# Cross-attention on one core: stack rows in two strips of 64, products of the maxima in pairs

## The chip, the cores and the metric

The kernel runs on one core of a Trainium2 chip. The metric is device time in microseconds (us) of one execution. Engines are named as in the profile: PE is TensorE (PEld its weight loads), DVE is VectorE, ACT is ScalarE, POOL is GpSimd, SP is SyncE, which issues the DMA transfers. SBUF is the working memory with 128 partitions (rows); PSUM has eight banks of 128 x 512 float32 into which PE writes.

## What is computed

A decoder layer over x (16 batches, 256 tokens, 128 features), in three blocks, each followed by a residual and a layer norm: a selective state space block, cross-attention to a context of 16 x 1601 x 64, and a mixture of eight experts. The change lies in the cross-attention:

```python
HEADS, D_K = 16, 8
qh = (q @ Wq + bq).reshape(B, LQ, HEADS, D_K).transpose(0, 2, 1, 3)
kh = (k @ Wk + bk).reshape(B, LKV, HEADS, D_K).transpose(0, 2, 1, 3)
vh = (v @ Wv + bv).reshape(B, LKV, HEADS, D_K).transpose(0, 2, 1, 3)
scores = einsum('bhqd,bhkd->bhqk', qh, kh) / sqrt(D_K)
attn = softmax(scores, axis=-1)
out = einsum('bhqk,bhkd->bhqd', attn, vh)
concat(out) @ Wo + bo
```

B is 16, LQ 256, LKV 1601. The softmax subtracts the largest score of each row.

## The kernel before, in words

Three stages follow each other: the state space stage, the attention stage (`attention_stage`) and the experts. The attention stage has an opening part for the first batch and then a loop over the 16 batches, one copy of it on each engine; the engines meet through semaphores only.

The sixteen heads are four groups g of four heads; a group's keys and queries are 32 rows (4 heads x 8). For float32 accuracy at the fast float32r rate each number is split in a high and a low part, and a product is the sum of three: high by high, low by high, high by low. The three are stacked: `stack[:, g, :]` holds in rows 0 to 95 three blocks of 32 rows, the 1601 columns of the keys, and behind them the 256 of the queries. `fill_stack` (L1078) copies them there with four DMAs per group, which SP issues. `spread_q` on POOL (L1171) makes `qblk[:, g, head, :]` from the query columns: for each head the rows of the other heads are zeroed, by a product with the 0/1 mask `own`. So one product over the 96 rows gives the scores of one head. The mask is built once, before the loop.

The maximum of each score row must be known before the exponentials. So PE computes all scores twice. First come the "units" (`unit`, L1276; the product is L1285): a unit is the product of one head, one tile of 128 queries and one of four quarters of the keys (400 or 402 columns), into one of three PSUM banks of `ps_m`. DVE reduces it to its maximum per query (`reduce`, L1465) and after the 32 units of a group takes the negated maximum over all (L1468), which PE transposes (the round "max") and a DMA copies into row 96 of `qblk` (`SR` is 96). Row 96 of `stack` is 1 for the keys. Then come the score products over 97 rows (L1328), with keys on the output partitions, two heads (512 columns) at a time, into the three banks of `ps_s`: they give score minus maximum. ACT takes the exponential into `pT` (L1416). `attend` (L1297) multiplies by the values: four heads with 32 output partitions each into `ps_o`, two steps later.

A batch has 52 steps (4 groups x 13 tiles of keys), two score products in each, and the loop takes two steps in a turn (26 turns): four score products with one unit behind each, a round if `ROUNDS` names one for the even step, the products of `attend` for two steps, the units that remain, a round for the odd step. The rounds are the projections and transpositions for the next batch and the normalisation of this one, into the bank `ps_x`. How many units a turn gets, 3 to 6, is worked out by `units_at` from `COST`, the columns of each step; 128 units make a batch. They run ahead: the first `AHEAD` = 45 units are done before the loop, so that a loop iteration does the units 45 and up, the last ones for the next batch. `todo[:4]` on DVE are reduced before the even round's result is drained.

A unit waits for a credit, `released(b, BUNITS, w - AHEAD)`: the unit three before it must be reduced, since there are three banks (for the first two units of an iteration one less may be open, as 128 is not a multiple of 3 and `m_buf` starts again). DVE waits for the count of `units`.

## Time and profile before

| | us |
|---|---|
| median of three runs | 2363.7 |
| lowest, highest | 2359.18, 2363.87 |
| the profiled execution | 2357.95 |
| its span, first to last instruction | 2355.2 |
| PE busy in it | 1984.0 (84%) |
| DVE busy | 1770.1 (75%) |
| ACT busy | 1307.8 (56%) |
| POOL busy | 862.4 (37%) |

The durations below come from the profiled execution. In the slice rows of the page the span is cut in 40 equal parts of 58.9 us; a digit is the busy share in tenths. The recorded length of a product includes its way through the array, so successive products overlap and the distance between two starts is what each takes. A row of the timeline may merge several instructions of one line; "x4" tells how many, and the time is then from the first start to the last end. The granted clock is 1.00 for 2.4 GHz and 0.50 for 1.2 GHz.

### The profile page before, as it was taken

How to read it: one execution, taken by the hardware profiler on the slowest of the kernel's cores; microseconds unless marked ns; L12 is line 12 of the kernel's file. 1: busy time of each engine (PE TensorE's matmuls, PEld its weight loads, DVE VectorE, ACT ScalarE, POOL GpSimd, SP SyncE). 2: the span in 40 equal slices, each digit the busy share in tenths (PEclk: the TensorE clock that was granted, in tenths of full speed). 3: DMA queues.
4: the chain of work that ended last, by engine and by line, in shares of the span. 5: the costliest groups of instructions: out<-in, count | busy, mean ns of one | idle time of the engine just before them, and what ended most of it. 6: DMA issues, size and time to landing. Idle time of an engine off the chain costs nothing. (4 is left out here: it accounts for less than half of the span.)

```text
span 2355.2 us, 48800 instructions
## 1 busy us (share of the span) xinstructions
PE 1984.0 (84%) x13818; PEld 1371.0 (58%) x13819; DVE 1770.1 (75%) x3589; ACT 1307.8 (56%) x2625; POOL 862.4 (37%) x1296
## 2 busy tenths in 40 slices
PE   3665666648999999999999999999999999609990
PEld 2554545535666666666666666666666666406660
DVE  6999999987777777777777777777777777632225
ACT  3544444422666666666666666666666666402331
POOL 4555555554223323323333242333234233250005
PEclk8778787765999999999999999999999999858995
DMA  7000000002112112111111022021121112210112
GB/s 157 1 1 0 0 0 1 1 14 56 35 30 49 31 31 43 37 31 36 41 32 38 21 47 44 19 49 31 31 49 31 31 37 43 62 42 24 29 29 75
DMA packets 93142, 80.01 MB, mean 34 GB/s; under 512 B 61349, under 2 KB 83502, under 8 KB 93102
## 3 DMA queue, kind: packets, MB, share of 16 engines
q1 hardware_dynamic: 91054, 75.35, 14.8%
q0 software_dynamic: 2048, 4.20, 0.6%
q8 instruction: 17, 0.28, 0.1%
q14 instruction: 23, 0.19, 0.0%
HBM read 21.37 MB, written 9.31 MB: 13 GB/s over the span
## 5 line engine op out<-in xcount | busy, mean ns | idle before, releaser
L1465 DVE TENSOR_REDUCE mx<-ps_m 128x1 f32<-128x400 f32 (+1 forms) x2093 | 1072.6, 567 | 337.5 <-PE ps_m L1285 336.3
L1416 ACT ACTIVATE pT<-ps_s 128x512 f32<-128x512 f32 (+1 forms) x1664 | 862.4, 601 | 326.9 <-PE ps_s L1328 288.8
L1285 PE MATMUL ps_m<-stack,qblk 96*128 96x400 f32 (+1 forms) x2093 | 764.9, 374 | 9.2 <-issue 4.5
L1328 PE MATMUL ps_s<-qblk,stack 97*128 97x512 f32 (+1 forms) x1664 | 687.6, 413 | 12.6 <-ACT pT L1416 12.3
L1285 PEld LDWEIGHTS ps_m<-stack,qblk 96*128 96x128 f32 x2093 | 395.5, 191 | 200.1 <-DVE mx L1465 151.3
L1297 PE MATMUL ps_o<-pT,V 128*32 128x256 f32 (+1 forms) x6672 | 447.0, 385 | 0.0
L1328 PEld LDWEIGHTS ps_s<-qblk,stack 97*128 97x128 f32 (+1 forms) x1664 | 308.6, 185 | 128.3 <-ACT pT L1416 70.7
L1171 POOL TENSOR_TENSOR qblk<-stack,own 96x1024 fp32r<-96x1024 f32 x68 | 128.9, 1895 | 567.2 <-DMA stack<-parts 343.3
L1297 PEld LDWEIGHTS ps_o<-pT,V 128*32 128x32 f32 (+1 forms) x6672 | 174.2, 109 | 159.6 <-ACT pT L1416 57.9
L294 POOL TENSOR_TENSOR dB<-du,b_sb 128x1024 f32<-128x1024 f32 x56 | 172.8, 3085 | 74.4 <-ACT b_sb L492 65.7
L1164 POOL TENSOR_TENSOR parts<-kq,unit_col 128x1601 fp32r<-128x1601 f32 (+1 forms) x32 | 55.4, 1732 | 392.1 <-ACT kq L1368 390.8
L1181 POOL TENSOR_TENSOR V<-vn,bv 128x32 f32<-128x32 f32 (+1 forms) x884 | 189.0, 252 | 10.6 <-POOL qblk L1171 5.3
L365 PE MATMUL ps_y<-hC,ident 128*128 128x256 f32 x512 | 169.1, 493 | 10.9 <-DVE y L694 5.8
L772 DVE TENSOR_TENSOR_SCAN h<-dA,dB 128x1024 f32<-128x1024 f32 x64 | 172.0, 2688 | 0.8 <-ACT dA L499 0.7
L365 PEld LDWEIGHTS ps_y<-hC,ident 128*128 128x128 f32 x512 | 126.3, 256 | 39.4 <-DVE y L694 7.3
L304 POOL TENSOR_TENSOR hC<-h,c_sb 128x1024 f32<-128x1024 f32 x32 | 85.3, 2665 | 145.7 <-DVE h L772 83.0
L358 PE MATMUL ps_c<-bc,pick 128*128 128x256 f32 x256 | 53.2, 338 | 85.7 <-DVE hC L781 76.7
L499 ACT ACTIVATE dA<-delta,a_neg 128x255 f32<-128x255 f32 x256 | 108.5, 498 | 20.4 <-DVE h L772 14.8
L1899 DVE TENSOR_TENSOR act_<-sg,e_ps_h 128x512 f32<-128x512 f32 x39 | 26.8, 688 | 108.9 <-ACT sg L1797 108.9
L1698 POOL DMA_INDIRECT Y<-y_slots,slot x32 | 30.6, 956 | 202.4 <-DMA y_slots<-yt 192.9
L358 PEld LDWEIGHTS ps_c<-bc,pick 128*128 128x128 f32 x256 | 41.8, 227 | 95.9 <-DVE hC L781 85.4
L492 ACT ACTIVATE b_sb<-ps_b 128x1024 f32<-128x1024 f32 x64 | 64.9, 1014 | 49.3 <-PE ps_b L358 49.2
(286 smaller groups left out, 2079.7 us busy)
## 6 DMA issues: line engine op xcount, KB each, us to landing
stack<-parts SPq DMA_DIRECT2D x136, 232.1 KB, 3.4
stack<-parts SPq DMA_DIRECT2D x68, 200.1 KB, 2.7
keys<-in_ctx_dram SPq DMA_DIRECT2D x18, 384.0 KB
w<-in_L_ffn_w_dram SPq DMA_DIRECT2D x8, 512.0 KB, 6.7
xt<-x_slots SPq DMA_DIRECT2D x42, 64.0 KB, 1.8
x_slots<-zero SPq DMA_DIRECT2D x4, 624.0 KB, 11.0
y_slots<-yt SPq DMA_DIRECT2D x39, 64.0 KB, 1.5
stack<-parts SPq DMA_DIRECT2D x68, 32.0 KB, 2.3
```

The source lines that it names most:

```text
L294: pool.tensor_tensor(out=dB[:, c % 2, :, :], in0=du[:, :].unsqueeze(1).to_broadcast([P, CH, L]), in1=b_sb[:, c % 2, :, :], op=ALU.mult).th ...
L358: last = pe.matmul(ps[:, n, :], pick[:, c * CH + n, :], bc[:, par, s, :], start=True, stop=True)
L365: last = pe.matmul(ps_y[:, 0:L], ident[:, :], hC[:, hc_buf(c), n, :], start=(c == 0 and n == 0), stop=(c == NCH - 1 and n == CH - 1))
L499: last = act.activation(dA[:, c % 2, n, 1:], delta[:, 1:], ACT.Exp, scale=a_neg[:, k:k + 1])
L772: dve.tensor_tensor_scan(flat(h[:, c % 2, :, :]), flat(dA[:, c % 2, :, :]), flat(dB[:, c % 2, :, :]), 0.0, ALU.mult, ALU.add).then_inc(S[" ...
L1171: pool.tensor_tensor(out=qblk[0:SR, g, :, :], in0=stack[0:SR, g, LK:].bitcast(F32).unsqueeze(1).to_broadcast([SR, HG, L]), in1=own[:, :, : ...
L1181: pool.tensor_tensor(out=V[0:p, t, heads, 0:DK], in0=vn[0:p, t, cols].rearrange("p (h d) -> p h d", d=DK), in1=b_v[0:p], op=ALU.add).then_ ...
L1285: pe.matmul(ps_m[:, m_buf(w), 0:cols], qblk[0:SR, g, head, P * tile:P * tile + P], stack[0:SR, g, k0:k0 + cols], start=True, stop=True).th ...
L1297: last = pe.matmul(ps_o[32 * h:32 * h + 32, g % 2, :], V[0:r, kt, HG * g + h, :], pT[0:r, s % (2 * PAIRED), h, :], start=(kt == 0), stop=( ...
L1328: pe.matmul(ps_s[0:r, half % 3, :, :], stack[0:SR + 1, g, P * kt:P * kt + r], qblk[0:SR + 1, g, 2 * i:2 * i + 2, :], start=True, stop=True ...
L1416: act.activation(pT[0:r, step % (2 * PAIRED), 2 * i:2 * i + 2, :], ps_s[0:r, half % 3, :, :], ACT.Exp, scale=DK ** -0.5).then_inc(S["exps" ...
L1465: dve.reduce_max(mx[:, par, u // 4, quarter:quarter + 1], ps_m[:, m_buf(w), 0:QUARTER[quarter][1]], AX.X).then_inc(S["reduced"], 1)
```

## The change

The rows of `stack` and `qblk` are laid out in two strips that begin at row 0 and at row 64. A strip holds the three blocks for two heads, 3 x 16 = 48 rows; rows 48 to 63 are zero; `SR` becomes 112, and the row of ones and of negated maxima is row 112. A score product runs over rows 0 to 112. A unit runs over the 48 rows of its strip, and units come in pairs: `units(w, b)` issues unit w of strip 0 and unit w + 1 of strip 1 one behind the other, with one wait for the credit of the second, into two banks. A pair stands behind the first score product of each step (`i == 0`), the rest behind the products of `attend`. DVE waits once for both and reduces them one after the other. `fill_stack` issues eight DMAs of 16 rows per group. Before the loop POOL zeroes rows 32 to 63 of the stack, SP waits for that before the first fill, and POOL builds the new mask from `own3`, with two selections and two additions. `AHEAD` becomes 46, an even number.

```diff
--- before.py
+++ after.py
@@ -914,11 +914,12 @@
 STEPS = G4 * KT
 UNITS = 32
 BUNITS = G4 * UNITS
-AHEAD = UNITS + 13
+AHEAD = UNITS + 14
 
 QUARTER = [(0, 400), (400, 400), (800, 400), (LK - 402, 402)]
 KCH = [(c * 512, min(512, LK - c * 512)) for c in range(4)]
-SR = 3 * 32
+STRIP, SROWS = 64, 48
+SR = STRIP + SROWS
 
 
 FIRST_ROUNDS = ([("ctx", c) for c in range(4)] + [("x", 0)] + [("k", c) for c in range(4)] + [("q", 0)]
@@ -961,9 +962,19 @@
     return due
 
 
-def units_at(s):
-
-    return [AHEAD + v for v in range(BUNITS * sum(COST[:s]) // sum(COST), BUNITS * sum(COST[:s + 1]) // sum(COST))]
+def units_at(t):
+
+
+    upto = lambda n: BUNITS // 2 * sum(COST[:n]) // sum(COST)
+    return [AHEAD + v for v in range(2 * upto(2 * t), 2 * upto(2 * t + 2))]
+
+
+def unit_of(w):
+
+
+    u = w % UNITS
+    strip, v = u % 2, u // 2
+    return w // UNITS % G4, strip, 2 * strip + v // 8, v // 4 % 2, v % 4
 
 
 def attention_stage(nc, a, X, ident, pre):
...
...
@@ -1078,11 +1090,13 @@
             def fill_stack(n, g):
 
                 stack_w = stack[:, :, :].bitcast(F32)
-                rows = slice(32 * g, 32 * g + 32)
-                sp.dma_start(stack_w[0:32, g, 0:LK], k_hi[rows, :].bitcast(F32)).then_inc(stack_in[g], 16)
-                sp.dma_start(stack_w[0:32, g, LK:], q_hi[rows, :].bitcast(F32)).then_inc(stack_in[g], 16)
-                sp.dma_start(stack_w[32:64, g, :], parts[rows, 0:LK + L].bitcast(F32)).then_inc(stack_in[g], 16)
-                sp.dma_start(stack_w[64:96, g, :], parts[rows, LK + L:].bitcast(F32)).then_inc(stack_in[g], 16)
+                for strip in range(2):
+                    rows = slice(32 * g + 16 * strip, 32 * g + 16 * strip + 16)
+                    first, second, third = (slice(STRIP * strip + 16 * n, STRIP * strip + 16 * n + 16) for n in range(3))
+                    sp.dma_start(stack_w[first, g, 0:LK], k_hi[rows, :].bitcast(F32)).then_inc(stack_in[g], 16)
+                    sp.dma_start(stack_w[first, g, LK:], q_hi[rows, :].bitcast(F32)).then_inc(stack_in[g], 16)
+                    sp.dma_start(stack_w[second, g, :], parts[rows, 0:LK + L].bitcast(F32)).then_inc(stack_in[g], 16)
+                    sp.dma_start(stack_w[third, g, :], parts[rows, LK + L:].bitcast(F32)).then_inc(stack_in[g], 16)
 
             def fill_row(rounds, g):
 
@@ -1093,6 +1107,7 @@
             sp.wait_ge(S["keys2_ready"], 4)
             load_keys(1)
             sp.wait_ge(S["parts_ready"], 4)
+            sp.wait_ge(S["gap_done"], 1)
             for g in range(G4):
                 fill_stack(0, g)
             fill_row(first_round("max", 0), 0)
@@ -1114,22 +1129,28 @@
                 sp.wait_ge(S["scores"], b * HALVES + 8 * KT)
                 fill_stack(b + 1, 3)
             for g in range(G4):
-                sp.wait_ge(stack_in[g], 64 * (NB + 1))
+                sp.wait_ge(stack_in[g], 128 * (NB + 1))
             sp.wait_ge(S["row_in"], 16 * (G4 * NB + 1))
             sp.wait_ge(S["keys_in"], 32 * (NB + 2))
 
         @block.gpsimd
         def _(pool):
-            pool.memset(own[:, :, :], 0.0).then_inc(S["own_done"], 1)
+            pool.memset(stack[32:STRIP, :, :].bitcast(F32), 0.0).then_inc(S["gap_done"], 1)
+            pool.wait_ge(S["gap_done"], 1)
+            pool.memset(own3[:, :, :, :], 0.0).then_inc(S["own_done"], 1)
             pool.wait_ge(S["own_done"], 1)
-            for part in range(3):
-                v = own[32 * part:32 * part + 32, :, 0]
-                pool.affine_select(out=v, in_=v, compare_op=ALU.is_gt, fill=1.0, base=0,
-                                   pattern=[[DK, HG]], channel_multiplier=-1).then_inc(S["own_done"], 1)
-                pool.wait_ge(S["own_done"], 2 + 2 * part)
-                pool.affine_select(out=v, in_=v, compare_op=ALU.is_gt, fill=0.0, base=DK,
-                                   pattern=[[DK, HG]], channel_multiplier=-1).then_inc(S["own_done"], 1)
-                pool.wait_ge(S["own_done"], 3 + 2 * part)
+            starts = [[STRIP, 2], [DK, 2], [16, 3]]
+            pool.affine_select(out=own3[:, :, :, :], in_=own3[:, :, :, :], compare_op=ALU.is_gt, fill=1.0, base=0,
+                               pattern=starts, channel_multiplier=-1).then_inc(S["own_done"], 1)
+            pool.wait_ge(S["own_done"], 2)
+            pool.affine_select(out=own3[:, :, :, :], in_=own3[:, :, :, :], compare_op=ALU.is_gt, fill=0.0, base=DK,
+                               pattern=starts, channel_multiplier=-1).then_inc(S["own_done"], 1)
+            pool.wait_ge(S["own_done"], 3)
+            third = own3[:, :, :, :].rearrange("p s h n -> p (s h) n")
+            pool.tensor_tensor(out=own[:, :, :], in0=third[:, :, 0:1], in1=third[:, :, 1:2], op=ALU.add).then_inc(S["own_done"], 1)
+            pool.wait_ge(S["own_done"], 4)
+            pool.tensor_tensor(out=own[:, :, :], in0=own[:, :, :], in1=third[:, :, 2:3], op=ALU.add).then_inc(S["own_done"], 1)
+            pool.wait_ge(S["own_done"], 5)
             pool.wait_ge(S["small_done"], 1)
 
             def copy_x(n, count):
@@ -1187,7 +1208,7 @@
             pool.wait_ge(S["set_done"], 1)
             pool.wait_ge(S["bank_free"], first_round("v", 3))
             for g in range(G4):
-                pool.wait_ge(stack_in[g], 64)
+                pool.wait_ge(stack_in[g], 128)
                 spread_q(g, g + 1)
                 spread_v(g, KT * (g + 1))
             with nc.Fori(0, NB, engines=[mybir.EngineType.Pool], hint_back_edge=True) as b:
@@ -1195,7 +1216,7 @@
                 copy_x((b + 1) % NB, b * 2 + 2)
                 split_keys(b + 1)
                 for g in range(G4):
-                    pool.wait_ge(stack_in[g], b * 64 + 64)
+                    pool.wait_ge(stack_in[g], b * 128 + 128)
                 pool.wait_ge(S["bank_free"], round_of(b, "k", 3))
                 split(b * 4 + 4)
                 pool.wait_ge(S["bank_free"], round_of(b, "v", 3))
@@ -1205,7 +1226,7 @@
                         pool.wait_ge(S["bank_full"], round_of(b, "x", 0))
                         pool.wait_ge(S["ln_steps"], b * LN_STEPS + LN_STEPS)
                         copy_x(b - 1, b * 2 + 3)
-                    pool.wait_ge(stack_in[g], b * 64 + 128)
+                    pool.wait_ge(stack_in[g], b * 128 + 256)
                     pool.wait_ge(S["scores"], b * HALVES + 2 * KT * (g + 1))
                     spread_q(g, b * 4 + g + 5)
                     pool.wait_ge(S["pv"], pv_done(b, KT * g + KT - 1))
@@ -1273,17 +1294,17 @@
                         last = pe.matmul(bank[:, D * t:D * t + D], ccT[:, P * t:P * t + P], wo[:, :], start=True, stop=True)
                 last.then_inc(S["bank_full"], 1)
 
-            def unit(w, b):
-
-                g, u = w // UNITS % G4, w % UNITS
-                head, tile, quarter = u // 8, u // 4 % 2, u % 4
-                k0, cols = QUARTER[quarter]
-                if u == 0:
+            def units(w, b):
+
+                if w % UNITS == 0:
                     pe.wait_ge(S["qblk_ready"], b * G4 + w // UNITS + 1)
-
-                pe.wait_ge(S["reduced"], w + 1 if w < AHEAD else released(b, BUNITS, w - AHEAD) + AHEAD)
-                pe.matmul(ps_m[:, m_buf(w), 0:cols], qblk[0:SR, g, head, P * tile:P * tile + P], stack[0:SR, g, k0:k0 + cols],
-                          start=True, stop=True).then_inc(S["units"], 1)
+                pe.wait_ge(S["reduced"], w + 2 if w < AHEAD else released(b, BUNITS, w + 1 - AHEAD) + AHEAD)
+                for v in (w, w + 1):
+                    g, strip, head, tile, quarter = unit_of(v)
+                    rows = slice(STRIP * strip, STRIP * strip + SROWS)
+                    k0, cols = QUARTER[quarter]
+                    pe.matmul(ps_m[:, m_buf(v), 0:cols], qblk[rows, g, head, P * tile:P * tile + P], stack[rows, g, k0:k0 + cols],
+                              start=True, stop=True).then_inc(S["units"], 1)
 
             def attend(b, g, kt):
 
@@ -1301,8 +1322,8 @@
             for kind, n in FIRST_ROUNDS[:-1]:
                 bank_round(kind, n, first_round(kind, n), None)
             pe.wait_ge(S["set_done"], 1)
-            for w in range(AHEAD):
-                unit(w, 0)
+            for w in range(0, AHEAD, 2):
+                units(w, 0)
                 if w == UNITS:
                     bank_round("max", 0, first_round("max", 0), None)
             pe.wait_ge(S["v_ready"], 4 * KT)
@@ -1317,7 +1338,7 @@
 
             with nc.Fori(0, NB, engines=[mybir.EngineType.PE], hint_back_edge=True) as b:
                 for t in range(STEPS // 2):
-                    todo = units_at(2 * t) + units_at(2 * t + 1)
+                    todo = units_at(t)
                     for half in range(4 * t, 4 * t + 4):
                         step, i = half // 2, half % 2
                         g, kt = step // KT, step % KT
@@ -1327,16 +1348,17 @@
                         pe.wait_ge(S["exps"], released(b, HALVES, half))
                         pe.matmul(ps_s[0:r, half % 3, :, :], stack[0:SR + 1, g, P * kt:P * kt + r],
                                   qblk[0:SR + 1, g, 2 * i:2 * i + 2, :], start=True, stop=True).then_inc(S["scores"], 1)
-                        if todo:
-                            unit(todo.pop(0), b)
+                        if todo and i == 0:
+                            units(todo[0], b)
+                            todo = todo[2:]
                     pair_rounds(2 * t, b)
                     for step in attended(t):
                         if step < 0:
                             attend(b - 1, G4 - 1, KT + step)
                         else:
                             attend(b, step // KT, step % KT)
-                    for w in todo:
-                        unit(w, b)
+                    for w in todo[::2]:
+                        units(w, b)
                     pair_rounds(2 * t + 1, b)
             for step in attended(0):
                 attend(NB - 1, G4 - 1, KT + step)
@@ -1440,7 +1462,7 @@
             dve.wait_ge(S["zero_done"], 1)
             dve.memset(V[:, :, :, DK:DK + 1], 1.0)
             for g in range(G4):
-                dve.memset(stack[SR:SR + 1, g, 0:LK].bitcast(F32), 1.0)
+                dve.memset(stack[96:SR + 1, g, 0:LK].bitcast(F32), 1.0)
             dve.sem_inc(S["reduced"], CREDIT3)
             dve.memset(pT[:, :, :, :].rearrange("p a h l -> p (a h l)"), 1.0)
             dve.memset(cc[:, :, :, :], 1.0).then_inc(S["set_done"], 1)
@@ -1460,9 +1482,10 @@
             def reduce(w, b):
 
                 par, u = w // UNITS % 2, w % UNITS
-                quarter = u % 4
-                dve.wait_ge(S["units"], b * BUNITS + w + 1)
-                dve.reduce_max(mx[:, par, u // 4, quarter:quarter + 1], ps_m[:, m_buf(w), 0:QUARTER[quarter][1]], AX.X).then_inc(S["reduced"], 1)
+                g, strip, head, tile, quarter = unit_of(w)
+                if strip == 0:
+                    dve.wait_ge(S["units"], b * BUNITS + w + 2)
+                dve.reduce_max(mx[:, par, 2 * head + tile, quarter:quarter + 1], ps_m[:, m_buf(w), 0:QUARTER[quarter][1]], AX.X).then_inc(S["reduced"], 1)
                 if u == UNITS - 1:
                     dve.wait_ge(S["reduced"], b * BUNITS + w + 1 + CREDIT3)
                     dve.tensor_reduce(out=neg[:, par, :], in_=mx[:, par, :, :], op=ALU.max, axis=AX.X, negate=True).then_inc(S["neg_ready"], 1)
@@ -1529,7 +1552,7 @@
 
             for w in range(AHEAD):
                 reduce(w, 0)
-                if w == UNITS:
+                if w == UNITS + 1:
                     drain("max", 0, first_round("max", 0), None)
             def pair_drain(s, b):
 
@@ -1539,7 +1562,7 @@
 
             with nc.Fori(0, NB, engines=[mybir.EngineType.DVE], hint_back_edge=True) as b:
                 for t in range(STEPS // 2):
-                    todo = units_at(2 * t) + units_at(2 * t + 1)
+                    todo = units_at(t)
                     for w in todo[:4]:
                         reduce(w, b)
                     pair_drain(2 * t, b)
```

## Rows read from the trace of the kernel before

**Rows 1.** The page, parts 1 and 2: busy us (share) xinstructions; tenths in 40 slices.

```profile
PE 1984.0 (84%) x13818; PEld 1371.0 (58%) x13819; DVE 1770.1 (75%) x3589; ACT 1307.8 (56%) x2625; POOL 862.4 (37%) x1296
...
PE   3665666648999999999999999999999999609990
```

**Rows 2.** Stretches: us, busy of PE, PEld, DVE, ACT, POOL, PE clock, DMA, GB/s.

```profile
1200.00:1700.00 500.00, 493.58 (x3962) 331.99 (x3961) 385.91 (x891) 341.96 (x692) 168.80 (x363) 1.00 0.17 35
```

**Rows 3.** View of the tile neg, 1100 to 1300 us: duration min/median/max, starts.

```profile
L1468 DVE TENSOR_REDUCE neg<-mx x9: 185/186/186, 1115.5 to 1297.9; 128x8 f32<-128x32 f32 x9
```

**Rows 4.** Timeline of PE in one turn: start, us, engine, line, operation, tiles, form.

```profile
1206.64 0.39 PE L1328 MATMUL ps_s<-qblk,stack 97*128 97x512 f32 x1
1206.88 0.35 PE L1285 MATMUL ps_m<-stack,qblk 96*128 96x400 f32 x1
1207.15 1.07 PE L1297 MATMUL ps_o<-pT,V 128*32 128x256 f32 x16
...
1208.49 0.35 PE L1285 MATMUL ps_m<-stack,qblk 96*128 96x402 f32 x1
1208.68 0.39 PE L1328 MATMUL ps_s<-qblk,stack 97*128 97x512 f32 x1
```

**Rows 5.** Timeline of PE and its weight loads in the expert stage.

```profile
2203.99 0.40 PE L1741 MATMUL e_ps_h<-w,x_hi 128*128 x1
2204.31 0.49 PE L1738 MATMUL e_ps_h<-b,two 2*128 x1
2204.73 0.50 PE L1741 MATMUL e_ps_h<-w_hi,x_hi 128*128 x1
2205.07 0.40 PE L1741 MATMUL e_ps_h<-w_hi,x_lo 128*128 x1
2205.31 0.40 PE L1741 MATMUL e_ps_h<-w,x_hi 128*128 x1
...
2204.73 0.19 PEld L1741 LDWEIGHTS e_ps_h<-w_hi,x_hi 128*128 128x128 f32 x1 [0.24 <-issue]
2204.84 0.19 PEld L1741 LDWEIGHTS e_ps_h<-w_hi,x_lo 128*128 128x128 f32 x1
```

**Rows 6.** Weight loads of ps_o: the timeline, and the group of all in 700:2000.

```profile
1204.35 0.13 PEld L1297 LDWEIGHTS ps_o<-pT,V 128*32 128x32 f32 x4
...
L1297 PEld LDWEIGHTS ps_o<-pT,V 128*32 128x32 f32 x5456 | 142.3, 109 | 126.4 <-ACT pT L1416 41.4 <-issue 21.0 <-POOL V L1181 2.4
```

**Rows 7.** Timeline around a PE product that waited for DVE, and a later run of reductions.

```profile
1203.11 1.04 DVE L1465 TENSOR_REDUCE mx<-ps_m 128x1 f32<-128x400 f32 x2
...
1203.74 0.44 PE L1285 MATMUL ps_m<-stack,qblk 96*128 96x400 f32 x1
...
1208.88 2.02 DVE L1465 TENSOR_REDUCE mx<-ps_m 128x1 f32<-128x402 f32 x4 [0.55 <-PE ps_m L1285]
```

**Rows 8.** Before the loop: stretch, products, POOL; and a memset of the first stage.

```profile
517.00:574.00 57.00, 36.14 (x105) 23.99 (x105) 43.32 (x72) 8.28 (x15) 28.82 (x73) 0.50 0.33 72
...
550.65 16.07 PE L1285 MATMUL ps_m<-stack,qblk 96*128 96x400 f32 x33 [4.52 <-issue]
...
574.69 0.54 PE L1285 MATMUL ps_m<-stack,qblk 96*128 96x400 f32 x1
...
527.57 1.84 POOL L1150 TENSOR_TENSOR keys<-keys,unit_col 128x768 fp32r<-128x768 f32 x2 [8.07 <-DMA keys<-in_ctx_dram]
...
548.65 1.89 POOL L1171 TENSOR_TENSOR qblk<-stack,own 96x1024 fp32r<-96x1024 f32 x1 [16.28 <-DMA stack<-parts]
...
L268 POOL MEMSET pick<- 128x4096 f32 x1 | 3.5, 3517 | 0.1
```

**Rows 9.** Timeline of SP, POOL and PE while the next batch's stack is filled.

```profile
1170.27 0.56 SPq L1082 DMA_DIRECT2D stack<-parts  x1
...
1175.76 1.89 POOL L1171 TENSOR_TENSOR qblk<-stack,own 96x1024 fp32r<-96x1024 f32 x1 [7.15 <-DMA stack<-parts]
...
1186.49 0.38 PE L1241 MATMUL ps_x<-ident,xs 128*128 128x128 f32 x2
```

More of the change, by code:

```diff
@@ L1000, in attention_stage @@
         own = sb("own", [SR, HG, 1])
+        own3 = sb("own3", [SR, 2, 2, 3])
         unit_col = sb("unit_col", [P, 1])
@@ L1025, in attention_stage @@
         ps_x = pb("ps_x", [P, 512])
-        names = ("w_in w_split keys2_ready first_split zero_done small_done set_done own_done scores exps pv "
+        names = ("w_in w_split keys2_ready first_split zero_done small_done set_done own_done gap_done scores exps pv "
                  "units reduced neg_ready bank_full bank_free row_in "
```

## The prediction

> **What bounds the kernel now.** I read the page first [rows 1]: TensorE (PE) is busy for 84% of the span, and in the slices from 11 to 37 its digit is 9. That is the attention stage. The view by stretches [rows 2] shows what stands behind the digit: in 500 us of this stage PE is busy for 493.6, VectorE (DVE) for 385.9, ScalarE for 342.0, and the granted clock is 1.00, the 2.4 GHz level. PE alone has no room. How long one batch takes comes from the negated maxima, of which a batch has four: nine in a row stand between 1115.5 and 1297.9 us, so eight intervals are 182.4 us and a batch is 91.2 us [rows 3]. Sixteen batches are 1459 us of the span of 2355.
>
> Then the timeline of PE, instruction by instruction [rows 4]. Between a score product (ps_s, 512 columns) and the product of a maximum behind it (ps_m, 400 columns) lie 0.23 us, and from that to the next score product 0.19; the recorded lengths (0.39 and 0.34 us) overlap, so start to start is what counts. At the 2.4 GHz level 512 columns are 0.213 us and 400 are 0.167: within such a run PE streams nearly without a gap. The gaps stand elsewhere, around the 16 products into ps_o. From the ps_m at 1206.88 to the one at 1208.49 pass 1.61 us. Taken off are 0.19 for the first product, 0.23 for the score product and 0.85 for the sixteen (two heads' halves of 256 columns in two passes count 0.213 us for each four that run together): 0.34 us are left for going to ps_o and coming back. The weights of ps_o occupy 32 columns of the array each, those of the others 128.
>
> **What the change does to PE.** A product of a maximum contracts over 96 rows now and over 48 then, in rows 0 to 47 or 64 to 111; the two of a pair may run together. So 128 products of 0.19 us become 64 slots of 0.19 us: 64 x 0.19 = 12.2 us less per batch, 195 us in all. That is the whole gain, if nothing else happens.
>
> Against it stands what a product over few rows costs between products over many. The trace has one: in the expert stage the bias product contracts over 2 rows and stands between products over 128, all of 512 columns [rows 5]. Products over 128 rows follow each other at 0.24 us (2205.07 to 2205.31). From 2203.99 to 2205.07 there are three slots, one being the product over 2 rows: 1.08 us in place of 0.72, so 0.36 us for going there and back. It is the same price as for ps_o (0.34). The rows show both halves: the next product's start is late by some 0.08 us each way, and its weights are no longer loaded in advance (the load and the product stand at the same start, 2204.73, and the product's record is 0.49 to 0.50 us long instead of 0.40), 0.10 us. So 0.18 each way, 0.35 for both. A score product over 97 rows and one over 96 pay nothing; one over 48 rows isn't in this trace. Its bounds are 0 (if 48 rows were treated like 96) and 0.36 us (like 2 rows). I take 0.35, since the product over 2 rows and the 32-column products, each a part of the array, both pay it.
>
> The Trainium skill says the same in "TensorEngine Tiling (Array Packing)", Key Properties: changing the tiling mode, and not only the tile, drains the engine. By that rule a contraction over 48 rows is the 64-row mode and each pair between score products pays twice. This is the rule that speaks against the change, and the product over 2 rows agrees with it (0.36 us); with the rule PE loses, without it the 12.2 us per batch are a gain.
>
> Where the pairs stand follows from COST and the new units_at. I counted them over the 26 turns of the loop (a turn is two steps: four score products, then the products into ps_o). 51 pairs stand between two score products, two in each turn but the first. 13 stand behind ps_o. A pair in the middle takes 0.19 + 0.35 = 0.54 us where two products took 0.38: +0.16, x 51 = **8.2 us per batch**. A pair behind ps_o shares the way back that is paid already and adds one way to the next product, 0.18, against the 0.19 saved: **0**.
>
> The second product's weights: if they load beside the first's, nothing is added. The four loads for four tiles of ps_o, 109 ns each, fit together into 0.13 us [rows 6], so they overlap. For two row tiles the bounds are 0 and 0.11 us, the distance of two full loads (2204.73 and 2204.84 [rows 5]). I take 0, nearest to the tile loads, and keep 64 x 0.1 x 16 = 102 us for the upper end.
>
> **The hand-off to VectorE.** The pair waits for a credit for its second product, and the banks remain three. So pair k+1 starts only when the first product of pair k has been reduced, and the reduction starts only when both of the pair are done. From the rows [rows 4, 7]: product start to reduction start 0.39 us (1208.49 to 1208.88), reduction 0.55 (two take 1.04 and four take 2.02, so a pace of 0.49 and 0.55 for the last), its end to the waiting PE 0.08 (1203.66 to 1203.74), the weights not loaded ahead 0.10 (0.44 against 0.35). That is 1.12 us from pair to pair. Today one product has three banks for this chain, 0.37 us each, below the pace of 0.42 at which PE comes, and it is hidden. PE's own way from the first pair of a turn to the second is 0.19 + 0.35 + 2 x 0.23 = 1.00: 0.12 late, in 25 turns, **3.0 us**. From a pair behind ps_o to the first of the next turn it is 0.19 + 0.23 + 0.35 = 0.77: 0.35 late. Of 13 such places 6 have a round (projection or transposition) in between that covers it; 6 pay 0.35, and the last one of the batch needs both reductions, since the last pair and the first of the next batch have the same two banks: 0.35 + 0.49 = 0.84. Together 2.1 + 0.84 = **2.9 us**. What is queued behind a waiting pair on PE is the score product, and behind this ScalarE, which has 30% to spare [rows 2].
>
> Per batch 8.2 + 3.0 + 2.9 = 14.1 us; x 16 = 226 us.
>
> **Before the loop.** The 45 products are paced by the reductions: 33 in 16.07 us, 0.49 each, at granted clock 0.50, the 1.2 GHz level [rows 8]. As 23 pairs the chain is product 0.54 (the record at 574.69) + 0.04 to the reduction + 0.55 + 0.08 + some 0.15 for the weights (between the 0.10 of the upper level and twice that) = 1.36 us per pair against 0.98: + 9 us once. SyncE issues eight copies per group where it issued four, 0.56 us each [rows 9]: group 0 of the first batch, for which GpSimd already waits (at 548.65 after 16.28 us idle [rows 8]), comes 2.5 us later. Together **11.5 us**. The memset of the gap, 7428 columns on GpSimd at the 3.5 us per 4096 of the pick0 memset, is 6.4 us; it ends about 525 us and GpSimd waits until 527.57 for the keys anyway: 0, and the excess over 2 us if it is slower.
>
> **Parts that cost nothing in the loop.** Each group's copies are issued 2.5 us longer. GpSimd's spread of group 0 begins at 1175.76 and lasts 1.9 us, and the products that need it come in the turn that ends with the round at 1186.49 and is a good 3 us long (91.2 / 26 = 3.5): 5 us of cover for 2.5 [rows 9]. Without the cover it is 2.5 x 16 = 40 us. Groups 1 to 3 have 32 products more. The row copies queued behind on SyncE are two to nine steps away. Spreading over 112 partitions and a score product over 113 rows have the same columns as before. DVE's memset from row 96 has the same columns.
>
> **Sum.** The profiled execution took 2357.95 us (span 2355.2; 2.75 around it), 0.25% below the median of 2363.7. 2358 + 226 + 11.5 = **2595 us**, +10%.
>
> **Rivals.**
> (a) The two products of a pair don't run together, so the change doesn't do what it says. For it: no row shows two row tiles side by side. Against: four column tiles do so in ps_o. Price 64 x 0.17 x 16 = 174 us: 2770.
> (b) No mode change for 48 rows. Against it the product over 2 rows. PE saves 12.2 us per batch, but the hand-off of 1.12 us stands against an own way of 0.65 (0.19 + 0.46) in 25 turns, 11.8 us, and of 0.42 behind ps_o, 6 x 0.70 + 1.19 = 5.4: +5.0 per batch, 80 in all: with the start 2450.
> (c) The other side: no mode change, and the reduction is never late, so that the 195 us are really won: 2358 - 195 + 11 = 2174. For it, DVE has 23% idle time. The point from which it decides is the hand-off h: the delays 25 x (h - 0.65) + 7 x (h - 0.42) + 0.49 and the start's 0.7 per batch eat the 12.2 us unless h is below 0.94 us; the rows give 1.12, piece by piece.
> (d) The clock. Without the rounds PE streams 104 x 0.213 + 128 x 0.167 + 26 x 0.85 = 66 of the 91 us of a batch today, and then 55 of 105. Before the loop the rows show the lower level while it streams 0.33 of every 0.49 us [rows 8]. If the stage stayed at 1.2 GHz, some 55 us more per batch: 2595 + 880, about 3480. Against it: the turns of the loop reach the upper level today with the gaps around ps_o, and the expert stage is at the upper level's pace (0.24 us for 512 columns) with two such gaps in each round [rows 5].
>
> **How the numbers follow.** Forecast 0.69, with its own range 2500 to 2710 (without the hand-off's 5.9 us per batch 2500, with separate weight loads 2697). (a) 0.12, (b) 0.09, (c) 0.04, (d) 0.04, and 0.02 for cases around no change. The range from 2440 to 2760 takes in the forecast and (b), and the part of (a) where only some of the 0.17 is paid; left out are (c), (d) and the rest of (a). A measurement of this kernel tells about 0.2% from no change. Faster 0.05, same 0.02, slower 0.93.
>
> **What would show it.** In the timeline of the profile after: the two products of a pair at nearly one start; a score product after a pair whose record is 0.10 us longer than others and whose weights start with it; 0.54 us from pair to next score product's own pace in place of 0.38. If the score product follows 0.19 us after the pair with its weights loaded ahead, it is (b) or (c). If the second starts 0.17 after the first, it is (a). The distance between the first and second pair of a turn should be 1.1 us; a shorter one makes the hand-off term wrong. The negated maxima should come every 26.3 us in place of 22.8.

## The result and the profile after

| | before | after |
|---|---|---|
| median, us | 2362.8 (2359.2 to 2363.9, 4 runs) | 2617.9 (2609.8 to 2619.3, 4 runs) |
| profiled execution, us | 2357.95 | 2619.34 |
| its span, us | 2355.2 | 2617.6 |

The change makes the kernel slower: the ratio is 1.108, 95% interval 1.105 to 1.110. The forecast was 2595 us; 23 us of the 255 were missing. Where a kernel's runs lie more than 1.5% apart, as those of the one below with one product over 48 rows do, its time and ratio are those of its faster runs.

The page of the changed kernel, parts 1 and 2, in the form of [rows 1]:

```profile
PE 2156.6 (82%) x13819; PEld 1166.2 (45%) x13820; DVE 1815.0 (69%) x3590; ACT 1380.2 (53%) x2625; POOL 866.2 (33%) x1295
...
PE   3666566559999999999999999999999999917991
...
PEclk8777877758999999999999999999999999956995
```

PE's digit is 9 in the attention stage as before, and the clock is full. The digits hide the loss, since a product's record also covers its way through the array. The stretch of 500 us, to set beside [rows 2], and the negated maxima beside [rows 3]:

```profile
1200.00:1700.00 500.00, 473.59 (x3410) 226.28 (x3410) 345.53 (x770) 316.45 (x597) 140.53 (x311) 1.00 0.21 30
...
L1491 DVE TENSOR_REDUCE neg<-mx x8: 185/186/188, 1120.3 to 1306.9; 128x8 f32<-128x32 f32 x8
```

In the same 500 us PE issues 3410 products where it issued 3962, and VectorE and ScalarE have both become idler: neither is busy enough to be the new bound by itself. The eight maxima make seven intervals in 186.6 us, 26.7 us each, and a batch of four is 106.6 us where it was 91.2. Sixteen times 15.4 are 247 us, and the loop begins 12 us later. Together 259 of the 262 us by which the span grew.

The timeline of PE and of its weight loads in one turn, to set beside [rows 4]:

```profile
1206.53 0.48 PE L1349 MATMUL ps_s<-qblk,stack 113*128 113x512 f32 x1
1206.94 0.45 PE L1306 MATMUL ps_m<-stack,qblk 48*128 48x400 f32 x2
1207.31 0.73 PE L1349 MATMUL ps_s<-qblk,stack 113*128 113x512 f32 x2
1208.08 0.45 PE L1306 MATMUL ps_m<-stack,qblk 48*128 48x400 f32 x2
1208.46 0.49 PE L1349 MATMUL ps_s<-qblk,stack 113*128 113x512 f32 x1
1208.88 1.07 PE L1318 MATMUL ps_o<-pT,V 128*32 128x256 f32 x16
...
1208.08 0.19 PEld L1306 LDWEIGHTS ps_m<-stack,qblk 48*128 48x128 f32 x2 [0.47 <-DVE mx L1488]
1208.46 0.19 PEld L1349 LDWEIGHTS ps_s<-qblk,stack 113*128 113x128 f32 x1 [0.19 <-ACT pT L1438]
```

Three things are to be seen. The two products of a pair ("x2") together take 0.45 us from first start to last end, and a single one of them is 0.44 us long: they run side by side, and their two weight loads too (0.19 for both). The score product behind a pair is 0.49 us long instead of 0.39, and its weights start with it at 1208.46 instead of ahead: the mode change. And from pair to pair it is 1.14 us.

### The profile page after: what moved, and what is told of

Same layout as the page of the kernel before. It is cut to its first block and busy times, and to the rows that moved or that the text cites. A ratio compares the mean times of both kernels' runs of the same rounds, so it can differ in the third digit from the quotient of the medians.

```text
span 2617.6 us, 47105 instructions
## 1 busy us (share of the span) xinstructions
PE 2156.6 (82%) x13819; PEld 1166.2 (45%) x13820; DVE 1815.0 (69%) x3590; ACT 1380.2 (53%) x2625; POOL 866.2 (33%) x1295
## 5 line engine op out<-in xcount | busy, mean ns | idle before, releaser
L1488 DVE TENSOR_REDUCE mx<-ps_m 128x1 f32<-128x400 f32 (+1 forms) x2094 | 1104.9, 569 | 482.9 <-PE ps_m L1306 438.5
L1438 ACT ACTIVATE pT<-ps_s 128x512 f32<-128x512 f32 (+1 forms) x1664 | 938.1, 595 | 520.3 <-PE ps_s L1349 453.2
L1349 PE MATMUL ps_s<-qblk,stack 113*128 113x512 f32 (+1 forms) x1664 | 712.7, 471 | 5.4 <-ACT pT L1438 5.4
L1306 PE MATMUL ps_m<-stack,qblk 48*128 48x400 f32 (+1 forms) x2094 | 477.5, 453 | 100.7 <-DVE mx L1488 73.5
L1318 PE MATMUL ps_o<-pT,V 128*32 128x256 f32 (+1 forms) x6672 | 452.6, 389 | 0.0
L1306 PEld LDWEIGHTS ps_m<-stack,qblk 48*128 48x128 f32 x2094 | 198.4, 186 | 491.9 <-DVE mx L1488 392.6
L1192 POOL TENSOR_TENSOR qblk<-stack,own 112x1024 fp32r<-112x1024 f32 x68 | 128.9, 1896 | 781.0 <-DMA stack<-parts 586.1
L1349 PEld LDWEIGHTS ps_s<-qblk,stack 113*128 113x128 f32 (+1 forms) x1664 | 275.0, 185 | 243.0 <-ACT pT L1438 133.3
```

Of the source, the lines that this page charges most:

```text
L1192: pool.tensor_tensor(out=qblk[0:SR, g, :, :], in0=stack[0:SR, g, LK:].bitcast(F32).unsqueeze(1).to_broadcast([SR, HG, L]), in1=own[:, :, : ...
L1306: pe.matmul(ps_m[:, m_buf(v), 0:cols], qblk[rows, g, head, P * tile:P * tile + P], stack[rows, g, k0:k0 + cols], start=True, stop=True).th ...
L1318: last = pe.matmul(ps_o[32 * h:32 * h + 32, g % 2, :], V[0:r, kt, HG * g + h, :], pT[0:r, s % (2 * PAIRED), h, :], start=(kt == 0), stop=( ...
L1349: pe.matmul(ps_s[0:r, half % 3, :, :], stack[0:SR + 1, g, P * kt:P * kt + r], qblk[0:SR + 1, g, 2 * i:2 * i + 2, :], start=True, stop=True ...
L1438: act.activation(pT[0:r, step % (2 * PAIRED), 2 * i:2 * i + 2, :], ps_s[0:r, half % 3, :, :], ACT.Exp, scale=DK ** -0.5).then_inc(S["exps" ...
L1488: dve.reduce_max(mx[:, par, 2 * head + tile, quarter:quarter + 1], ps_m[:, m_buf(w), 0:QUARTER[quarter][1]], AX.X).then_inc(S["reduced"], 1)
```

## The experiments

Theory 1: the loss is made of two terms, mode changes of 0.35 us there and back around each pair, and a hand-off of some 1.14 us from pair to pair, as VectorE's first reduction must be done before the next pair. Theory 2: it is the mode change alone, and the hand-off is hidden behind it. Each kernel ran on one chip together with the kernel before (medians 2358 to 2363 us), and its ratio is to those runs.

| kernel | us | ratio (95%) | expected, us |
|---|---|---|---|
| half reductions | 2541 | 1.075 (1.074 to 1.077) | 2540 |
| one product over 112 rows | 2520 | 1.067 (1.065 to 1.069) | 2455 |
| the same, half reductions | 2410 | 1.020 (1.019 to 1.022) | 2345 |
| one product over 48 rows | 2959 | 1.253 (1.244 to 1.262) | 2618 |
| layout alone | 2407 | 1.018 (1.017 to 1.020) | 2363 to 2370 |
| pairs over 112 rows | 2646 | 1.120 (1.118 to 1.122) | 2640 |
| fewer visits to ps_o | 2399 | 1.015 (1.013 to 1.017) | 2295 |
| layout, x early | 2376 | 1.007 (1.005 to 1.008) | 2363 to 2370 |
| the same, one unit in four over 48 rows | 2514 | 1.065 (1.064 to 1.067) | 163 more |
| changed kernel, x early | 2617 | 1.107 (1.105 to 1.109) | 2618 |
| root later | 2350 | 0.995 (0.994 to 0.997) | 2350 |
| second pair moved to ps_o | 2494 | 1.057 (1.054 to 1.059) | 2498 |

**Is the hand-off to VectorE a cost of its own?** The changed kernel with shorter reductions:

```diff
-dve.reduce_max(mx[...], ps_m[:, m_buf(w), 0:QUARTER[quarter][1]], AX.X)
+dve.reduce_max(mx[...], ps_m[:, m_buf(w), 0:QUARTER[quarter][1] // 2], AX.X)
```

> The changed kernel with each maximum taken over half the columns of its product (200 or 201), so the maxima are not the full ones; nothing else differs. Theory 1 (mode changes of 0.35 us per pair and, beside them, a hand-off of 1.14 us from pair to pair): the reduction is 0.2 us shorter, the hand-off 0.93, below PE's own 1.00 in the middle of a turn; gone are 25 x 0.12 us and about 7 x 0.2 us and 0.4 us at the batch's end, 4.5 to 5 us per batch, and some 5 us before the loop: about 2540 us. Theory 2 (the whole loss is the mode change, the hand-off lies beside it): within 10 us of 2618.

2541 us, 77 less, as theory 1 has it. VectorE is busy for 69% of the span in the changed kernel and nowhere the bound, and yet its time counts, since PE waits for the first reduction of each pair. Theory 2 falls.

**And the mode change?** One product over all 112 rows takes the place of the pair; the second product and its head's maxima are left out:

```diff
-for v in (w, w + 1):
+for v in (w,):
-    rows = slice(STRIP * strip, STRIP * strip + SROWS)
+    rows = slice(0, SR)
-    ...then_inc(S["units"], 1)
+    ...then_inc(S["units"], 2)
...
-dve.reduce_max(mx[...], ps_m[:, m_buf(w), ...], AX.X)
+dve.reduce_max(mx[...], ps_m[:, m_buf(w - strip), ...], AX.X)
```

> The changed kernel with one product over rows 0 to 111 in place of each pair of products over 48 rows; the second product is left out and VectorE reduces the first's bank twice. PE streams as much as in the changed kernel, without a mode change. Theory 1: the mode changes go (51 x 0.35 + 13 x 0.18 us per batch), but the hand-off is now the bound inside a turn: about 2455 us, still slower than before the change. Theory 2: without mode changes the pairs win what they promise: about 2175 us.

> As the one product over 112 rows, and each maximum over half the columns. Theory 1: hand-off 0.93 us against an own way of 0.65, so 25 x 0.28 + 6 x 0.5 + 0.9 us per batch stay: about 2345 us, some 110 us below the run with full reductions. Theory 2: the same as that run, about 2175.

2520 and 2410 us. Taking away the mode change alone gives 98 us, the short reductions alone 77, both 208: 33 us more than the sum. Each hides part of the other: between 700 and 2000 us PE waits 46.6 us for VectorE in the changed kernel and 182.6 us where the mode changes are gone. Theory 2's 2175 us isn't seen in either: even with no mode change around the maxima, and half of their products left out, the kernel with pairs is slower than the one before. But both are 65 us above what I expected. The timeline of the full-reduction kernel:

```profile
1203.50 0.35 PE L1306 MATMUL ps_m<-stack,qblk 112*128 112x400 f32 x1
1203.68 0.64 PE L1349 MATMUL ps_s<-qblk,stack 113*128 113x512 f32 x2
1204.64 0.42 PE L1306 MATMUL ps_m<-stack,qblk 112*128 112x400 f32 x1 [0.32 <-DVE mx L1488]
```

1.14 us again from one to the next, with PE idle for 0.32 where the changed kernel spends the time on mode changes. The hand-off term is right; what it lacks is below.

**Does the second product ride for free?** Only the first product of each pair, over rows 0 to 47, is issued:

```diff
-for v in (w, w + 1):
+for v in (w,):
-    rows = slice(STRIP * strip, STRIP * strip + SROWS)
+    rows = slice(0, SROWS)
-    ...then_inc(S["units"], 1)
+    ...then_inc(S["units"], 2)
...
-dve.reduce_max(mx[...], ps_m[:, m_buf(w), ...], AX.X)
+dve.reduce_max(mx[...], ps_m[:, m_buf(w - strip), ...], AX.X)
```

> The changed kernel with only the first product of each pair, over rows 0 to 47; the second is left out and VectorE reduces the first's bank twice. The mode changes stay. Theory 1: the second product runs wholly beside the first, so leaving it out gives nothing: within 10 us of 2618. Rival (the second product or its weights cost 0.05 to 0.1 us each): 50 to 100 us less, 2520 to 2570.

Neither happened: 2959 us (its four runs lie between 2940 and 3039), 341 us more for less work. The page shows why, and so do two stretches; the last row is the kernel with one product over 112 rows:

```profile
PEclk8777777597689669767887779658676978765996
...
1200.00:1300.00 100.00, 96.50 (x480) 46.03 (x479) 52.85 (x121) 48.25 (x92) 22.56 (x38) 0.70 0.15 23
...
1400.00:1500.00 100.00, 94.67 (x545) 42.93 (x544) 59.84 (x129) 55.92 (x105) 27.64 (x63) 0.85 0.21 29
...
1200.00:1700.00 500.00, 426.02 (x3281) 238.10 (x3284) 365.85 (x807) 326.68 (x629) 154.00 (x330) 0.99 0.23 33
```

The granted clock moves between its two levels, 1.2 and 2.4 GHz, all through the stage; its mean is 0.76 between 1200 and 1700 us. The changed kernel issues the same products at the same places, plus a second one beside each of these, and has a granted clock of 0.99 to 1.00 there; the kernel with one product over 112 rows, which also has one per pair, has 0.99 with PE busy for only 85% of the stretch. So neither the number of products nor PE's busy time (96.50 of 100 here) decides by itself; the second strip's 48 rows do make the difference in this stage. It is in part my rival (d), missed by the changed kernel and reached one step further. For the question asked, the rows at the upper level answer: from pair to next score product it is 0.38 us in the changed kernel (1208.08 to 1208.46 above) and 0.38 with the second product left out:

```profile
1203.01 0.45 PE L1306 MATMUL ps_m<-stack,qblk 48*128 48x400 f32 x1
1203.39 0.73 PE L1349 MATMUL ps_s<-qblk,stack 113*128 113x512 f32 x2
```

The second product costs PE nothing. In the Trainium skill, "TensorE: Matmul & The Clock Gate", Part 3, products in different row groups run at once, with starts a few ns apart. The trace agrees (0.45 us for both). By Part 1 of the same page of the Trainium skill the clock follows how busy PE has been. Here the profile's busy share was 0.96 with the fall and 0.95 and 0.85 without it (a record is also longer at the lower level), so that share can't be read as the page's measure.

**What does each part of the change cost?** The layout alone: strips, eight copies per group, SR 112, but units one by one over rows 0 to 111, in the order of before. And the pairs over 112 rows, one line from the changed kernel:

```diff
-rows = slice(STRIP * strip, STRIP * strip + SROWS)
+rows = slice(0, SR)
```

> The strips' layout alone: stack and mask in two strips, eight copies per group, SR 112, zeroed gap, but units one by one over rows 0 to 111 in the order of the kernel before. Theory 1: 2.5 us before the loop and nothing in it: 2363 to 2370 us. Rival (the doubled copies or the wider spread come late): up to 2.5 us per batch, 2400.

> The changed kernel with one line different: both products of a pair contract over rows 0 to 111 (rows of other heads are zero), so no mode change and no running together. Theory 1 (pairing costs by itself): PE's way from pair to pair is 0.84 us, the hand-off 1.3 (0.19 more for the second product), so 25 x 0.47 + 6 x 0.7 + 1.2 us per batch: about 2640 us, some 10 to 40 above the changed kernel. Theory 2 (only mode changes cost): like the kernel before, about 2370.

2646 us for the pairs, near the 2640 expected. So the ladder is: before 2363, layout 2407 (+44), pairs in it 2646 (+239), the 48-row strips 2618 (-28). Pairing, which was to make the strips possible, costs most on this way; the strips by themselves win 28 us over the same pairs in full rows, what is left of 195 us after the mode changes.

The layout's 44 us was a miss. Its timeline of SP, POOL and PE:

```profile
1139.55 0.52 SPq L1094 DMA_DIRECT2D stack<-parts  x1
...
1144.22 0.59 SPq L1097 DMA_DIRECT2D stack<-parts  x1
...
1147.82 1.90 POOL L1190 TENSOR_TENSOR qblk<-stack,own 112x1024 fp32r<-112x1024 f32 x1 [14.64 <-DMA stack<-parts]
1149.87 2.77 POOL L1200 TENSOR_TENSOR V<-vn,bv 128x32 f32<-128x32 f32 x13 [0.16 <-PE ps_o L1316]
1153.32 0.61 POOL L1156 TENSOR_TENSOR xs<-X,unit_col 128x256 f32<-128x256 f32 x1 [0.68 <-POOL V L1200]
...
1153.98 0.44 PE L1256 MATMUL ps_x<-ident,xs 128*128 128x128 f32 x2 [1.27 <-POOL xs L1156]
...
1159.19 0.45 PE L1304 MATMUL ps_m<-stack,qblk 112*128 112x400 f32 x1 [1.40 <-DVE mx L1484]
```

Group 3's copies are issued last, at the end of a batch; on GpSimd the copy of x for the next batch stands behind that group's spread, and PE's round x, in the first turns of the next batch, waits for it. Two turns on there is a second gap of 1.40 us, for VectorE. Together they are 2.7 us per batch, and 16 x 2.7 = 43.

**Is that the cause?** The copy of x moved ahead of group 3's spread:

```diff
-copy_x((b + 1) % NB, b * 2 + 2)
...
+if g == 3:
+    pool.wait_ge(S["bank_full"], round_of(b, "turn", 0))
+    copy_x((b + 2) % NB, b * 2 + 4)
```

and the one at the head of the loop dropped; one more stands before the loop. In the three kernels with this edit the copy for the second batch, made before the loop, takes the first batch's x, so the second batch's queries, and with them its results, are those of the first; the work is the same.

> The strips' layout alone, units one by one, and GpSimd's copy of the next batch's x moved ahead of the spread of group 3, so that it no longer waits for that group's copies. Theory (the 44 us of the layout alone are the round x waiting for GpSimd, which waits for the eight copies of group 3, and what follows from that wait): 2363 to 2370 us. Rival (the copies or the wider spread cost elsewhere too, or the traffic disturbs): 2385 or more stays.

> The changed kernel with the same earlier copy of x. Its trace shows no wait of the round x for GpSimd, since the batch is longer and the first turns too: within 8 us of 2618. Rival (the copies cost the changed kernel what they cost the layout alone): 2575.

The layout stood 44 us above the kernel before and now stands 15 above it: 29 us go, and 1 in the changed kernel. So the wait for the copy of x is shown to be the larger part of the layout's price, if not all as expected, and also that the changed kernel doesn't pay for it: its turns are longer, and GpSimd is ready by then. Of the 15 us that stay, 2.7 are before the loop (the first score product at 576.83 for 574.10), and 0.65 us per batch (10 us) are the next consumer in the same line, the ctx round, now waiting for the keys:

```profile
1147.17 0.66 PE L1256 MATMUL ps_x<-ident,keys 128*128 128x128 f32 x4 [0.65 <-POOL keys L1172]
```

**The price of a mode change alone.** In the layout with x early, every fourth unit contracts over its strip's 48 rows, without a partner:

```diff
...
+rows = slice(STRIP * (head // 2), STRIP * (head // 2) + SROWS) if u % 4 == 1 else slice(0, SR)
```

> As layout_early_x, but the unit of the second quarter (one of four, 32 per batch) contracts over the 48 rows of its strip, alone, without a partner. Theory (each product over 48 rows between products over more than 96 pays 0.35 us, behind ps_o 0.18): some 26 x 0.35 + 6 x 0.18 = 10.2 us per batch, 163 us above layout_early_x. If the price were only there for pairs, or hidden, no difference; if the clock falls too, far more, with a granted clock below 0.9 in the loop.

138 us above its base, where 163 were expected, at a clock of 1.00. The timeline gives the single price:

```profile
1202.01 0.39 PE L1352 MATMUL ps_s<-qblk,stack 113*128 113x512 f32 x1
1202.34 0.44 PE L1309 MATMUL ps_m<-stack,qblk 48*128 48x400 f32 x1
1202.71 0.50 PE L1352 MATMUL ps_s<-qblk,stack 113*128 113x512 f32 x1
1203.05 0.35 PE L1309 MATMUL ps_m<-stack,qblk 112*128 112x400 f32 x1
```

1.04 us for what takes 0.23 + 0.19 + 0.23 = 0.65 otherwise: 0.39 there and back, 0.04 more than I took. Set beside the base's trace place by place, 23 of the 32 products of a batch cost 0.33 to 0.45 us each and nine, seven of them next to ps_o, 0.13 to 0.20: 10.3 us per batch, or 164, as expected. 2.1 us per batch come back, since the ctx round's wait for the keys disappears (0.65) and waits for ScalarE and VectorE shrink. The Trainium skill says in "TensorEngine Tiling (Array Packing)", Key Properties, that a change of tiling mode drains the engine. With 48 rows among 113 the trace agrees, at 0.39 us for the round trip.

**If both terms are right, the order of the pairs should matter.** The changed kernel, nothing left out, with the second pair of each turn right ahead of the products into ps_o:

```diff
-if todo and i == 0:
+if todo and half == 4 * t:
     units(todo[0], b)
     todo = todo[2:]
...
 pair_rounds(2 * t, b)
+if todo:
+    units(todo[0], b)
+    todo = todo[2:]
```

> The changed kernel with the second pair of each turn moved from between two score products to right ahead of the products into ps_o (behind the even round); nothing is left out. Theory (each way of a mode change 0.18 us, hand-off 1.14 us): a pair there has one extra way instead of two, 25 x 0.18 = 4.5 us per batch, and the way from the first pair to it is 0.19 + 0.35 + 3 x 0.23 = 1.23 us, above the hand-off, so another 25 x 0.12 = 3.0: 7.5 us per batch, 120 us in all, about 2498 us, up to 25 more if the round x waits for GpSimd again. Rival (going from the pair to ps_o is a full change of its own, 0.35): only the hand-off's part, about 2570. Either way it stays slower than the kernel before, whose units need no mode change.

2494 us, 124 less than the changed kernel, where 120 were expected; the rival's 2570 is out. From a pair to ps_o is one way only (1203.94 to 1204.32 below, the same 0.38 us as from a pair to a score product), and three score products between the pairs cover the hand-off: where nothing else stands between them the distance is 1.27 us, without a wait. The rows show the one place per batch where a second pair still waits, for 0.16 us at a distance of 2.02; VectorE has other work there, of which more below:

```profile
1201.92 0.45 PE L1306 MATMUL ps_m<-stack,qblk 48*128 48x400 f32 x2
1202.31 1.01 PE L1349 MATMUL ps_s<-qblk,stack 113*128 113x512 f32 x3
1203.15 0.64 PE L1254 MATMUL ps_x<-ident,keys 128*128 128x128 f32 x4
1203.94 0.45 PE L1306 MATMUL ps_m<-stack,qblk 48*128 48x400 f32 x2 [0.16 <-DVE mx L1491]
1204.32 1.07 PE L1318 MATMUL ps_o<-pT,V 128*32 128x256 f32 x16
```

**Fewer visits to ps_o, in the kernel before.** The same price stands around ps_o, 26 times per batch, so I did its products in 14 visits:

```diff
+SLOTS = 6
+VISITS = {0: (-2, 0), 2: (0, 4), 4: (4, 8), 6: (8, 13), 8: (13, 16), 10: (16, 20), 12: (20, 26), 14: (26, 28),
+          16: (28, 32), 18: (32, 36), 20: (36, 39), 21: (39, 40), 22: (40, 44), 24: (44, 50)}
...
-pT = sb("pT", [P, 2 * PAIRED, HG, L])
+pT = sb("pT", [P, SLOTS, HG, L])
```

> The kernel before, with the products into ps_o done in 14 visits of mostly four steps instead of 26 of two, and six slots of pT instead of four. The same 0.35 us should be paid per visit: 12 visits less are 4.2 us per batch, 67 us in all: about 2295 us, 20 to 40 us more if exponentials and reductions come late in the longer runs of score products. If the price lies in the products and not in going there and back, no change: 2363.

A clear miss: 2399 us, slower than before by 36. The longer run of score products:

```profile
1201.43 0.39 PE L1333 MATMUL ps_s<-qblk,stack 97*128 97x512 f32 x1
...
1201.85 0.47 PE L1333 MATMUL ps_s<-qblk,stack 97*128 97x512 f32 x1
...
1202.34 0.47 PE L1333 MATMUL ps_s<-qblk,stack 97*128 97x512 f32 x1
...
1202.82 0.47 PE L1333 MATMUL ps_s<-qblk,stack 97*128 97x512 f32 x1
...
1203.40 1.93 PE L1302 MATMUL ps_o<-pT,V 128*32 128x256 f32 x32
1205.27 0.45 PE L1290 MATMUL ps_m<-stack,qblk 96*128 96x400 f32 x1
...
1246.80 0.70 PE L1258 MATMUL ps_x<-xT,wq 128*128 128x256 f32 x2 [0.57 <-ACT xT L1370]
```

A visit of 32 products takes 1.87 us, 0.16 over the 1.71 of its streaming; one of 16 took 1.00, 0.15 over. So the price is per visit, and it was saved. It was given back by waits: the last score products of the run come 0.48 to 0.49 us apart, near ScalarE's pace (eight exponentials in 4.03 us), instead of 0.42; rounds wait for ScalarE's drains, as at 1246.80; and between 700 and 2000 us PE waits 16.6 us for VectorE at the maxima, for 3.9 before. No run took these apart. The visits of before are also ScalarE's time to catch up.

**A version that beats both.** In the timeline of before one gap of 0.78 us per batch stands in front of a score product, for ScalarE, which itself waits 1.94 us for VectorE ahead of the layer norm's logarithm:

```profile
1147.72 0.50 PE L1328 MATMUL ps_s<-qblk,stack 97*128 97x512 f32 x1 [0.78 <-ACT pT L1416]
```

The kernel before, with that pair of instructions issued behind the second exponential of the next turn:

```diff
+if half == 4 * (END_AT // 2 + 3) + 1:
+    root(b)
...
-if t == END_AT // 2 + 2:
-    root(b)
```

> The kernel before with one edit: ScalarE's logarithm and exponential of the layer norm are issued behind the second exponential of turn 6 instead of at the end of turn 5, where they wait 1.94 us for VectorE and PE then 0.78 us for ScalarE, once per batch. Theory: 16 x 0.78 = 12 us less, 2350. Rival (VectorE then waits for them and is late with the reductions): no gain or some us more.

2350 us, 0.5% faster than before (interval 0.3 to 0.6%), with the gap of 0.78 us gone from PE's waits and the one for VectorE (0.3 us once per batch) left.

## Why the prediction was right, and where it was not

**The gain of running together:** right. Both products of a pair fly in the time of one, weights included; the bounds for the second load and for rival (a) weren't needed.

**The mode change, 0.35 us there and back:** right in kind and nearly in size, 0.39 where it was measured alone. It had been read from a product over 2 rows [rows 5] and from ps_o [rows 4].

**The hand-off, 1.12 us from pair to pair:** 1.14 measured, also at the batch's end (1235.60 to 1237.23, 1.63 for 1.61). Its price of 5.9 us per batch (94 us) and the start's 9 stand against 77 us won by shorter reductions.

**The sum per batch, 14.1 us against 15.4:** this is the term that was too small, 1.3 us x 16 = 21 of the missing 23. I had put only reductions in VectorE's chain. But it does other work too (70.4 us busy per batch before [rows 2] less 128 x 0.49 = 8 us), and what falls between two pairs lengthens the hand-off. Once per batch this is plain in the changed kernel:

```profile
1253.10 0.19 DVE L1491 TENSOR_REDUCE neg<-mx 128x8 f32<-128x32 f32 x1
1253.21 0.44 DVE L1523 TENSOR_TENSOR xb<-xa,bo 128x256 f32<-128x256 f32 x1
1253.68 0.49 DVE L1526 BATCH_NORM_STATS2 a_st<-xb 128x6 f32<-128x128 f32 x2
1254.09 2.18 DVE L1488 TENSOR_REDUCE mx<-ps_m 128x1 f32<-128x400 f32 x4
...
1252.73 0.45 PE L1306 MATMUL ps_m<-stack,qblk 48*128 48x400 f32 x2
...
1254.70 0.45 PE L1306 MATMUL ps_m<-stack,qblk 48*128 48x400 f32 x2 [0.86 <-DVE mx L1488]
```

1.97 us from pair to pair: 0.83 of the 1.3. Another 0.39 stand where VectorE writes the normalised batch (1275.70 to 1277.23, 1.53 us). What is left is small and partly cancels: the hand-off is 0.02 longer than summed in some 30 places, and PE's wait for ScalarE, 0.78 us per batch before, is 0.33. In the kernels without mode changes, where PE's own way is shorter, more of VectorE's other work is exposed. The first place in the kernel with one product over 112 rows:

```profile
1207.65 0.42 PE L1306 MATMUL ps_m<-stack,qblk 112*128 112x400 f32 x1
1207.91 0.63 PE L1349 MATMUL ps_s<-qblk,stack 113*128 113x512 f32 x2
1210.30 0.42 PE L1306 MATMUL ps_m<-stack,qblk 112*128 112x400 f32 x1 [1.76 <-DVE mx L1488]
```

2.65 us from one to the next, and 1.67 at the second (1231.24 to 1232.91): over the 1.12 these are 2.1 us per batch, 33 of the 65 us by which that expectation was too low. Most of the rest is that some twenty other distances are 1.18 to 1.21 us, whose cause is open. The 65 us of the run with half reductions, and the distance from rival (b)'s 2450 to the 2520 measured, I take for the same, but no run took this work away alone.

**Before the loop, 11.5 us:** 12.2 (the first score product at 586.25 for 574.10), with pairs every 1.40 us for 1.36. The memset took 6.28 us and was covered, as said.

**The parts that cost nothing in the loop:** this step failed. I looked at group 0's copies, with 5 us of cover, and passed over group 3's, which have none: behind them on GpSimd stands the copy of x for PE. The layout alone pays 44 us for its doubled copies, near the 40 that the prediction named for a missing cover. It didn't hurt the forecast only because the changed kernel is slow enough to hide it.

**The rivals:** (a), (b) and (c) are out by the timeline and the runs. (d) didn't happen, but the run with one product of 48 rows, at a mean clock of 0.76, shows that it was a real rival.

## What to carry to other kernels

Count what stands around the products that use rows of the array side by side: here a round trip of 0.39 us stood around a pair that saved 0.19, and moving the second pairs to a place where a change stood already, with more work ahead of them, won back half of the loss. For a group that is issued and awaited as one, count the banks: with three banks for pairs, an engine that is idle 30% of the time became part of PE's chain. Banks for two groups would be the remedy to try; no run here had them. When a copy is split in more, follow the last one issued in a loop iteration to its consumers in the next, not the first.

## What the runs showed of the hardware that I had not expected

The granted clock doesn't follow PE's busy share in the profile: with the second product of each pair left out the stage ran at 0.76 of full clock in the mean and the kernel 341 us longer, with a busy share of 0.96; with it at 0.99 to 1.00, with a busy share of 0.95; and with one product over 112 rows in its place at 0.99, with 0.85. Leaving work out made the kernel slower.
